# Two of a unit's 128 exponential tiles leave ScalarE's wide steps: VectorE computes them as a polynomial in the quads with convolution

### What is the reference?

```python
q = heads_of(_qz_ring(layernorm(tokens) + rx_theta))        # (image, head, 4096, 8)
scores = jnp.einsum('bhsd,bhtd->bhst', q, q) / np.sqrt(D)   # D = 8
attn = jax.nn.softmax(scores, axis=-1)
ctx = jnp.einsum('bhst,bhtd->bhsd', attn, q)
attn_out = ctx @ w_comb.T + b_comb
x1 = _ln(x + attn_out, g1, beta1)
zf = jnp.cos(x1[..., :8]) * jnp.cos(ry_theta)
h = jax.nn.relu(zf @ w1.T + b1)
t = t + _ln(x1 + h @ w2.T + b2, g2, beta2)
```

### What does the change do?

A unit now has 42 wide steps, and its last two slabs are made singly by TensorE into the shared bank `misc`, one after the other. In the quads with convolution (0 to 11) VectorE copies each out of the bank with a scaling to powers of two, and then computes 2 to that power from SBUF with ten further instructions of 128 x 512 in fp32: the nearest whole number by an added constant, the fraction, a polynomial of the sixth degree, and the whole number put into the exponent bits. In the other four quads ScalarE takes the two exponentials from the bank, each as an instruction of 128 x 512, behind its wide steps 3 and 5. Just ahead of the product of a unit's last key tile TensorE waits for the two tails. The background table and VectorE's program are re-ordered around them.

```diff
-    UNIT_STEPS = -(-SLABS // WIDE)
+    UNIT_STEPS, TAIL = divmod(SLABS, WIDE)
...
+    def tail_pe(self, pe, qd, u, i):
+
+        m, slab = self.misc, self.UNIT_STEPS * self.WIDE + i
+        t, h = divmod(slab, 4)
+        rows = slice(32 * h, 32 * h + 32)
+        m.pe_take(pe)
+        if u == 0:
+            pe.wait_ge(self.a_switched, qd * self.PARTS + self.PARTS)
+        m.pe_give(self.nc.tensor.matmul(m.bank[:], self.a[rows, t * P:(t + 1) * P], self.bst[u % 2][rows, :], start=True, stop=True))
+        self.tail_given[u] = m.p
...
+    def tail_in_dve(self, dve, i):
+        m = self.misc
+        m.dve_take(dve)
+        m.dve_give(self.nc.vector.tensor_scalar(self.e_tail[:, i, :], m.bank[:], LOG2E / HD ** 0.5, None, ALU.mult))
+        m.dve_wait_given(dve)
+
+    def tail_fraction_dve(self, dve, n, i):
+
+        v, x = self.nc.vector, self.e_tail[:, i, :]
+        st = Steps(dve, self.tail_dv, self.tail_base(n, i))
+        st.link(v.tensor_scalar(self.whole[:], x, WHOLE, None, ALU.add))
+        st.link(v.scalar_tensor_tensor(out=x, in0=self.whole[:], scalar=WHOLE, in1=x, op0=ALU.subtract, op1=ALU.subtract))
+        st.link(v.tensor_scalar(self.acc_sb[:], x, EXP2[-1], EXP2[-2], ALU.mult, ALU.add))
+        st.link(v.tensor_tensor(self.acc_sb[:], self.acc_sb[:], x, ALU.mult))
+        return st
+
+    def tail_power_dve(self, dve, st, i):
+
+        v, x, bits = self.nc.vector, self.e_tail[:, i, :], self.whole[:].bitcast(I32)
+        for c in EXP2[-3::-1]:
+            st.link(v.scalar_tensor_tensor(out=self.acc_sb[:], in0=self.acc_sb[:], scalar=c, in1=x, op0=ALU.add, op1=ALU.mult))
+        st.link(v.tensor_scalar(bits, bits, 255, 23, ALU.bitwise_and, ALU.logical_shift_left))
+        st.link(v.scalar_tensor_tensor(out=x, in0=self.acc_sb[:], scalar=1.0, in1=self.whole[:], op0=ALU.add, op1=ALU.mult))
+        assert st.n == self.TAIL_STEPS, st.n
...
+        if t == self.UNIT - 1:
+            tail_ready(u)
...
+    def tail_by_dve(self, pe, qd):
+        return lambda u: pe.wait_ge(self.tail_dv, qd * (UNITS * self.TAIL * self.TAIL_STEPS) + self.tail_base(u + 1, 0))
+
+    def tail_by_act(self, pe):
+        return lambda u: pe.wait_ge(self.misc.free, self.misc.base + (self.tail_given[u] + 1))
...
+    TAIL_AFTER = (3, 5)
+
+    def quad_act(self, act, qd, tails=None):
...
-            width = len(self.slabs(j))
-            self.nc.scalar.activation(self.e_of(j)[:], self.sc[k % self.SC][:, 0:width, :], ACT.Exp,
+            self.nc.scalar.activation(self.e[j % self.NE][:], self.sc[k % self.SC][:], ACT.Exp,
                                       scale=1.0 / HD ** 0.5).then_inc(self.exp_done, 1)
+            if tails and j in self.TAIL_AFTER:
+                i = self.TAIL_AFTER.index(j)
+                if i == 0:
+                    act.wait_ge(self.pv_done, qd * (UNITS * self.UNIT) + (u * self.UNIT + self.PV_START))
+                act.wait_ge(self.misc.full, tails(u) + i)
+                self.nc.scalar.activation(self.e_tail[:, i, :], self.misc.bank[:], ACT.Exp,
+                                          scale=1.0 / HD ** 0.5).then_inc(self.misc.free, 1)
...
                 conv.turned_dve(dve, 0)
+                at.tail_in_dve(dve, 0)
                 conv.sample_dve(dve, n + LEAD, 1, st, 2)
                 conv.turned_dve(dve, 1)
+                at.tail_in_dve(dve, 1)
                 conv.sample_dve(dve, n + LEAD, 1, st, 3)
                 conv.turned_dve(dve, 2)
                 conv.sample_dve(dve, n + LEAD + 1, 0, st, 0)
                 if with_ffn:
                     ffn.gate_norm_dve(dve, m, m, 2)
+                tail = at.tail_fraction_dve(dve, 2 * n, 0)
+                at.tail_power_dve(dve, tail, 0)
                 conv.product_dve(dve, n + LEAD, 0)
...
                     at.stage_dve(dve, qd + 1, p)
+                tail = at.tail_fraction_dve(dve, 2 * n, 1)
+                at.tail_power_dve(dve, tail, 1)
                 conv.product_dve(dve, n + LEAD, 1)
...
                     ffn.turned_dve(dve)
+                for i in range(at.TAIL):
+                    at.tail_in_dve(dve, i)
                 conv.ring_dve(dve, n + LEAD, st)
...
                 if with_ffn:
-                    ffn.second_dve(dve, m)
+                    ffn.turned_z_dve(dve)
+                tail = at.tail_fraction_dve(dve, 2 * n + 1, 0)
+                if with_ffn:
+                    ffn.chunk_dve(dve, 0)
+                at.tail_power_dve(dve, tail, 0)
+                if with_ffn:
+                    ffn.chunk_dve(dve, 2)
+                tail = at.tail_fraction_dve(dve, 2 * n + 1, 1)
+                at.tail_power_dve(dve, tail, 1)
+                if with_ffn:
+                    ffn.outcome_dve(dve, m)
...
-                for i, k in enumerate((49, 53, 70, 72, 74, 76, 77) if final else (53, 56, 72, 74, 76, 78, 79)):
+                for u, ks in ((0, (12, 16)), (1, (51, 53) if final else (55, 57))):
+                    for i, k in enumerate(ks):
+                        bg[k0 + k] = lambda p=p, u=u, i=i: at.tail_pe(pe, qd, 2 * p + u, i)
+                for i, k in enumerate((49, 56, 70, 73, 76, 78, 79) if final else (53, 59, 72, 75, 78, 80, 81)):
                     if with_ffn:
                         bg[k0 + k] = lambda m=m, i=i: ffn.item_pe(pe, m, i)
...
-                bg[k0 + 6] = lambda u=u: at.finish_pe(pe, qd * UNITS + u)
+                for i, k in enumerate((2, 4)):
+                    bg[k0 + k] = lambda u=u, i=i: at.tail_pe(pe, qd, u, i)
+                bg[k0 + 7] = lambda u=u: at.finish_pe(pe, qd * UNITS + u)
```

More of the change, by code:

```diff
@@ L38 @@
 SIN_HALF = [(-1) ** k / (2.0 ** (2 * k + 1)) / float(np.prod(np.arange(1, 2 * k + 2, dtype=np.float64))) for k in range(8)]
+LOG2E = 1.4426950408889634
+WHOLE = float(3 * 2 ** 22 + 127)
+EXP2 = (-0.6931471880312091, 0.24022650922391114, -0.05550357095292996, 0.009618056659554591, -0.001339087213000517,
+        0.0001546145159741114)
 class Steps:
@@ L727, in __init__ @@
         self.e = [sb(f"e{i}", [P, self.WIDE, CHUNK]) for i in range(self.NE)]
-        self.e_tail = sb("e_tail", [P, self.SLABS - self.WIDE * (self.UNIT_STEPS - 1), CHUNK])
-        assert (self.UNIT_STEPS - 1) % self.NE == 0 and self.QUAD_STEPS % self.SC == 0
+        self.e_tail = sb("e_tail", [P, self.TAIL, CHUNK])
+        self.whole = sb("tail_whole", [P, CHUNK])
+        self.tail_dv, self.tail_given = sem("tail_dve"), {}
+        assert self.UNIT_STEPS % self.NE == 0 and self.QUAD_STEPS % self.SC == 0
         self.acc_sb, self.rs = sb("acc_sb", [P, CHUNK]), sb("rs", [P, 16])
@@ L802, in switch_a_dve @@
         if not first:
-            used = (UNITS - 1) * self.UNIT_STEPS + self.last_slab(part) // self.WIDE + 1
+            used = (UNITS - 1) * self.UNIT_STEPS + min(self.last_slab(part) // self.WIDE + 1, self.UNIT_STEPS)
             dve.wait_ge(self.sc_ready, (qd - 1) * self.QUAD_STEPS + used)
@@ L865, in slabs, with e_of, tail_base @@
     def slabs(self, j):
-        return range(self.WIDE * j, min(self.WIDE * (j + 1), self.SLABS))
-    def e_of(self, j):
-        return self.e_tail if j == self.UNIT_STEPS - 1 else self.e[j % self.NE]
+        return range(self.WIDE * j, self.WIDE * (j + 1))
+    def e_of(self, slab):
+        j, i = divmod(slab, self.WIDE)
+        return self.e_tail[:, i, :] if j == self.UNIT_STEPS else self.e[j % self.NE][:, i, :]
+    def tail_pe(self, pe, qd, u, i):
[7 more added lines that the diff above has]
+        self.tail_given[u] = m.p
+    TAIL_STEPS = 10
+    def tail_base(self, n, i):
+        return (n * self.TAIL + i) * self.TAIL_STEPS
+    def tail_in_dve(self, dve, i):
[18 more added lines that the diff above has]
+        assert st.n == self.TAIL_STEPS, st.n
     def scores(self, pe, k):
@@ L884, in exp_for, with values @@
         u, t = divmod(g, self.UNIT)
-        return u * self.UNIT_STEPS + (4 * t + 3) // self.WIDE
-    def values(self, pe, g, qd):
+        return u * self.UNIT_STEPS + min((4 * t + 3) // self.WIDE, self.UNIT_STEPS - 1)
+    def values(self, pe, g, qd, tail_ready):
         u, t = divmod(g, self.UNIT)
@@ L894, in values @@
             pe.wait_ge(self.v_switched, qd * self.PARTS + (t // self.PART + 1))
+        if t == self.UNIT - 1:
+            tail_ready(u)
         for h in range(4):
-            j, i = divmod(4 * t + h, self.WIDE)
-            last = self.nc.tensor.matmul(self.acc[32 * h:32 * h + self.E1, :], self.v[:, t, h, :], self.e_of(j)[:, i, :],
+            last = self.nc.tensor.matmul(self.acc[32 * h:32 * h + self.E1, :], self.v[:, t, h, :], self.e_of(4 * t + h),
                                          start=(t == 0), stop=(t == self.UNIT - 1))
@@ L907, in first_scores, with quad_pe @@
             self.scores(pe, k)
-    def quad_pe(self, pe, qd, background, follows):
+    def tail_by_dve(self, pe, qd):
+        return lambda u: pe.wait_ge(self.tail_dv, qd * (UNITS * self.TAIL * self.TAIL_STEPS) + self.tail_base(u + 1, 0))
+    def tail_by_act(self, pe):
```

(66 more changed lines are left out.)

### What did one profiled run look like?

One profiled execution on the slowest core, in us unless ns is written; L12 is line 12 of the kernel. 1 busy time (PEld: TensorE's weight loads), 2 busy tenths in 40 slices (PEclk: granted clock), 3 DMA queues, 4 the chain that ended last, 5 costly groups with the idle time before them and its releaser, 6 DMA issues. The chain is left out here.

```text
span 8625.8 us, 173032 instructions
## 1 busy us (share of the span) xinstructions
PE 7447.9 (86%) x59247; PEld 2103.5 (24%) x59247; DVE 3993.2 (46%) x15307; ACT 7581.3 (88%) x6027; POOL 1124.6 (13%) x1165
## 2 busy tenths in 40 slices
PE   4555988888989999999999999999999898898966
PEld 2442222122222222222222222222222221122224
DVE  5765333333334555555555555555543332333551
ACT  1224999999999999999999999999999999999941
POOL 2552111111111111111111111111100000000000
PEclk7777999999999999999999999999999999999977
DMA  6552111111111121111112111112100000000037
GB/s 197 157 151 72 46 47 45 48 51 49 49 45 51 50 55 54 53 51 51 49 54 55 52 52 51 49 54 55 51 20 10 12 11 7 12 10 10 22 88 212
DMA packets 508076, 486.07 MB, mean 56 GB/s; under 512 B 229657, under 2 KB 411481, under 8 KB 506722
## 3 DMA queue, kind: packets, MB, share of 16 engines
q0 software_dynamic: 92880, 304.42, 12.2%
q1 hardware_dynamic: 414354, 170.70, 7.7%
HBM read 401.66 MB, written 73.33 MB: 55 GB/s over the span
## 5 line engine op out<-in xcount | busy, mean ns | idle before, releaser
L947 ACT ACTIVATE e<-sc 128x1536 f32<-128x1536 f32 x5376 | 7279.7, 1657 | 139.4 <-PE sc L878 133.9
L897 PE MATMUL acc<-e,v_cur 128*9 128x512 f32 x32256 | 4307.5, 598 | 31.3 <-DVE acc_sb L829 31.2
L878 PE MATMUL sc<-b_unit,a_cur 32*128 32x512 f16 x16384 | 2166.5, 386 | 569.2 <-ACT e L947 546.1
L878 PEld LDWEIGHTS sc<-b_unit,a_cur 32*128 32x128 f16 x16384 | 537.2, 91 | 4447.9 <-ACT e L947 4049.3
L579 POOL DMA_INDIRECT corners<-table,idx_st x873 | 837.3, 959 | 4787.1 <-ACT e L947 4488.9
L897 PEld LDWEIGHTS acc<-e,v_cur 128*9 128x9 f32 x32256 | 485.9, 88 | 978.5 <-issue 945.2
L603 DVE SCALAR_TENSOR_TENSOR val<-corners,w_st,val 128x128 f32<-128x128 f32 x2619 | 712.5, 345 | 8.1 <-DVE f_lg L1073 3.1
L829 DVE COPY acc_sb<-acc 128x512 f32<-128x512 f32 x129 | 89.0, 690 | 1024.0 <-PE acc L897 1006.6
L526 PE MATMUL cf_ps_t<-ident,cf_val 128*128 128x128 f32 x1152 | 171.5, 308 | 266.0 <-DVE cf_val L447 161.5
L501 ACT COPY cf_val_t<-cf_ps_t 128x512 f32<-128x512 f32 (+1 forms) x96 | 44.4, 479 | 387.9 <-PE cf_ps_t L526 276.0
L626 DVE TENSOR_TENSOR t_out<-misc,xt 128x128 f32<-128x128 f32 x96 | 28.0, 292 | 674.3 <-PE misc L658 674.3
(11 more groups left out here) (368 smaller groups left out, 4833.6 us busy)
## 6 DMA issues: line engine op xcount, KB each, us to landing
table<-pix SPq DMA_DIRECT2D x8, 2304.0 KB, 13.7
ew<-in_ew SPq DMA_DIRECT2D x16, 1024.0 KB, 7.9
ew<-in_ew SPq DMA_DIRECT2D x64, 256.0 KB, 6.7
corners<-table,idx_st POOLq DMA_INDIRECT x873
x_ch<-in_x SPq DMA_DIRECT2D x4, 2048.0 KB, 9.7
qn<-q SPq DMA_DIRECT2D x64, 128.0 KB
ctx<-ctx_t SPq DMA_DIRECT2D x128, 64.0 KB, 1.9
out<-e_exp SPq DMA_DIRECT2D x32, 256.0 KB, 2.1
```

What stands on the lines that cost most here:

```text
L878: last = self.nc.tensor.matmul(self.sc[k % self.SC][:, i, :], self.a[rows, t * P:(t + 1) * P], self.bst[u % 2][rows, :], start=True, stop= ...
L897: last = self.nc.tensor.matmul(self.acc[32 * h:32 * h + self.E1, :], self.v[:, t, h, :], self.e_of(j)[:, i, :], start=(t == 0), stop=(t == ...
L947: self.nc.scalar.activation(self.e_of(j)[:], self.sc[k % self.SC][:, 0:width, :], ACT.Exp, scale=1.0 / HD ** 0.5).then_inc(self.exp_done, 1)
```

### How long did it take before?

| what | value |
|---|---|
| time, median of three | 8615.09 us |
| profiled execution: its own time | 8627.62 us |
| profiled execution: span | 8625.8 us |
| ScalarE (ACT) busy | 7581.3 us, 88% |
| TensorE (PE) busy | 7447.9 us, 86% |
| VectorE (DVE) busy | 3993.2 us, 46% |
| GpSimd (POOL) busy | 1124.6 us, 13% |
| exponentials of 128 x 1536 | 5376 |
| exponentials of 128 x 1024 | 128 |

### What happened to the run time?

The kernel now needs 3.0% more time.

The changed kernel takes 8884.46 us (8870.94 to 8889.66, eight executions) against 8624.03 us for the kernel before beside it: a ratio of 1.030, 95% interval 1.0289 to 1.0311. It is 3% slower, about 260 us. The profiled execution has a span of 8878.0 us, 252 us more than before.

What follows compares the result with a forecast made beforehand. The prediction took ScalarE to set the pace where the change acts. Its terms 33 + 42 - 8 - 10 = 57 us saved gave 8558 us, range 8505 to 8625 us; faster by over 0.3% had 0.72.

Steps and rivals of the forecast that it cites:

- what VectorE's new work does to TensorE: Ahead of the convolution's product, the first of a pair's tails comes about 2 us late: 0.3 us for 32 pairs, 10 us.
- The slack that was counted on: In TensorE's table, its waits for ScalarE were to absorb most of the delay from VectorE's tails, leaving 10 us charged.
- the amount of VectorE's work: On VectorE, 22 added instructions of 128 x 512 per unit: about 13 us per unit, 54% busy becoming about 76%.
- The prediction's own way to the other side: VectorE empties the shared bank late, TensorE stands before scores: 2.5 us per unit in 64 units, 8708 us; slower 0.12.
- ScalarE's saving: The 43rd exponential dropped in 96 of 128 units: about 1.05 us of ScalarE's time each, 101 us at most.
- 33 us: Quads 0 to 3, 32 units: TensorE has 10% to spare, so the whole saving is kept, 33 us.
- the 42 us forecast: The 64 units with the feed-forward part: TensorE has 7% to spare; 0.65 us kept each, 42 us.
- 8 us were charged: The last 32 units: one ScalarE instruction becomes two, an estimated 0.25 us each, minus 8 us.

### Why was the prediction wrong?

The prediction said 8558 us, 57 us faster; the kernel took 8884 us, 260 us more than before. The kernel after the change has 42 exponentials of three tiles per unit on ScalarE; the unit's last two tiles go singly through a PSUM bank that is shared with all background work, and in quads 0 to 11 VectorE computes their exponentials. Each step by itself:

**The main cause.** TensorE's background work runs in a fixed order between the score products, and each piece goes through one shared PSUM bank that VectorE must have emptied, with the right result ready. The change made VectorE late for these pieces in the eight quads with both convolution and feed-forward part, TensorE stood in front of its next scores, and ScalarE ran dry behind it: its idle time there rose from 1.45 to 5.50 us per unit ((3778.4 - 3685.9)/64 and (4008.1 - 3656.2)/64), while its busy time fell by 0.46 us only. Those 64 units carry 230 of the 252 us by which the profiled span grew. Two causes of lateness account for 243 of the 260 us: VectorE's arithmetic, and the place of one item, the transposes of `f_zf` (the cosines of the feed-forward part). With the arithmetic left out and these transposes three steps later, the kernel took 8647 us, 18 us above the kernel before on the same chip, and quads 4 to 11 took 3774.0 us where they had taken 3778.4 us before the change.

**The step that failed: what VectorE's new work does to TensorE.** The prediction put 10 us on it, for the first of a pair's tails, and held that TensorE's waits for ScalarE would absorb the rest. Leaving the arithmetic out alone gave 147 us back. It also looked only at the arithmetic, and not at where the two bank reads of the odd unit were put. They stand between `f_ctx_t` (the attention's result for the feed-forward part, transposed at step 53) and a fixed chain of 23.4 us that ends in `f_zf` (first the ring, the norm and rotations that make the next image's queries, then the first half of the feed-forward part). The diff has the second of them at step 57 and the transposes of `f_zf` at step 72: 15 steps, at ScalarE's 1.36 us per step (2732.9/2009) 20.4 us, for 0.38 us of the tail's product, 0.87 us of its read and the start behind it, and the chain: 24.6 us. Before, the chain could start behind step 53, 19 steps ahead: 25.8 us, enough for the chain, and no wait for `f_zf` is seen there. After the change TensorE stood about 4.5 us for it in each of a quad's first three pairs; in the last, where there were 17 steps, 2.4 us. Moving one item of the table by three steps took the wait from 96.2 to 9.5 us in 3000 us of trace and gave back 70 us, or 96 us with the arithmetic gone. The wait itself was the same, 96 us, with and without the arithmetic, which shows that it was a matter of order and not of the arithmetic.

**The slack that was counted on.** The prediction took the waits of TensorE for ScalarE, 1514.3 us for the weight loads of the scores in 3000 us of trace, for slack that absorbs delays. They are many and short: 1771 of them, the longest 2.3 us, and the longest of the score products themselves 1.4 us. Scores are held in two buffers, and a delay of four microseconds is longer than any of these waits. In the place looked at, a wait of 4.61 us on TensorE became 3.63 us on ScalarE.

**TensorE's clock fell behind such a wait.** The prediction had no term for it. In the 4 us behind the wait of 4.61 us the granted clock was 0.50, the 1.2 GHz level, where the 10 us windows on either side had 1.00, the 2.4 GHz level. The Trainium skill, "TensorE: Matmul & The Clock Gate", Part 1, says that the clock has these two levels and is set by how busy the engine has been; the trace agrees. The transposes behind the wait took 401 ns each instead of 275 ns with the item moved, a value product of eight matmuls 1.90 us instead of 1.05 us, and ScalarE stood another 0.92 us before its next exponential. TensorE's busy time for the same work in quads 4 to 11 rose from 3516 to 3561 us; but with only the transposes moved it stayed at 3562 us, so that the wait for `f_zf` doesn't explain this rise alone. No run here separates what the clock cost from the waits that brought it down.

**Right: the amount of VectorE's work, wrong: what it can stand beside.** The prediction had about 13 us per unit and 76% busy. VectorE's busy time in quads 4 to 11 rose by 13.3 us per unit ((2894.7 - 2041.2)/64); the ten instructions of a tail take 6.4 us from first to last, and VectorE is 73% busy (2180 of 3000 us). The sequence of the lateness at the first product was foreseen as well (TensorE waited 1.2 us for `t_out`, the convolution's result, in three of four pairs, 22.0/18), but not that the delay is passed on to the gate's transposes, the convolution's transposes and the unit's last value product: without the even units' arithmetic the kernel took 91 us less, without the odd units' 57 us less. The same arithmetic in the kernel before, at the same places but without the added trips through the bank, cost 39 us. So VectorE's share of busy time did not set the price. The prediction's own way to the other side, 2.5 us of stall per unit for 8708 us, named the mechanism and sized it too low: the idle time grew by 4.05 us per unit.

**ScalarE's saving was sized too high.** 1.05 us per unit was counted. In quads 0 to 3, where little stood in the way, ScalarE's busy time fell by 0.88 us per unit and 0.44 us of idle time came back, so that 0.44 us was left: 14.1 us in 32 units where 33 us were forecast. In quads 4 to 11 the 42 us forecast had become a loss, and they were not to be had even without the lateness: with the arithmetic left out and the transposes moved, ScalarE's busy time there was 47.1 us less than before the change and its idle time 42.7 us more (135.2 against 92.5 us), so that 4.4 us were left. Of TensorE's waits for VectorE the largest then was for the accumulator's copy, at the start of each unit: 45.1 us in 3000 us of trace, against 6.7 us before the change. The rest of the idle time was not taken apart.

**The last four quads lost more than forecast.** 8 us were charged for splitting 128 x 1024 into two of 128 x 512, 0.25 us per unit, a figure that no row gave. Quads 12 to 14 lost 17.1 us: 0.17 us per unit more busy (1384.2/24 against 1380.1/24), and 0.54 us more idle ((1411.6 - 1384.2)/24 against (1394.5 - 1380.1)/24). The split was about right; the idle time, through the added trips of the bank, was left out. From 6700 to 7800 us TensorE now waits for ScalarE to read a tail out of the bank before it can make the next one, a wait that the kernel before doesn't have:

```profile
PE misc L890 <- ACT e_tail L1011: 21.2, 18, 1.4
```

These quads also carry the 18 us that stay when both causes are removed: with the arithmetic left out and the transposes moved, quads 0 to 3 were 14.9 us and quads 4 to 11 4.4 us shorter than before the change, but quads 12 to 14 were 15.2 us longer and the part behind them, the last quad and the experts, 18.1 us longer (8641.2 - 7863.9 against 8625.8 - 7866.6).

What stays open: why the arithmetic costs 147 to 173 us in the new table and 39 us in the old one. The time in which VectorE stood ready in front of the convolution's product (304.7 us in 52 waits before) is used up by the arithmetic in both: 4.1 us of it are left in the changed kernel and 5.6 us with the arithmetic alone added to the kernel before, but 249.5 us in 50 waits with the trips through the bank and no arithmetic. So the trips themselves take 0.9 us of it per product (5.9 against 5.0 us). That is little, but it comes on top of a slack already spent: TensorE waited 22.0 us for the product's result in the changed kernel and 6.4 us with the arithmetic in the old table. In the changed kernel the last value product also waits for the tails (18.0 us in 24 pairs, none without the even units' arithmetic), which nothing does where the arithmetic's result is unused. That these make up the difference is argued from the traces, and no run shows the shares.

### What carries over to other kernels?

When work moves from the engine that sets the pace to a "half idle" one, price it by deadlines and not by busy share: for each result that an in-order engine takes from a fixed table, count the steps between the last thing that its chain must wait for and the step that takes it, and compare with the chain's length in the trace. Here 20.4 us of table stood against 24.6 us of work, and that could be read from the diff and the trace of before (1.36 us per step, 23.2 us for the chain). The two buffers of scores in front of the pacing engine hid 1.0 us of a delay of 4.6 us; results late by one to four microseconds added 4.05 us of idle time per unit where the moved work had saved 0.46 us of busy time.

### What did the runs show of the hardware?

On VectorE the fp32 instructions of 128 x 512 from SBUF come in two prices: 427 ns for a tensor and constants (`TENSOR_SCALAR`, L911), 691 to 696 ns for two tensors (`TENSOR_TENSOR` and `SCALAR_TENSOR_TENSOR`, as L919) or for a PSUM source (L902). The Trainium skill, "VectorE: DVE Perf Modes", "The perf-mode tier table", puts fp32 in SBUF at twice the rate for `tensor_scalar` and at the single rate for `tensor_tensor`; the trace has the same order, and at this size the instruction takes 1.6 times as long, not twice. A single exponential of 128 x 1536 behind a wait takes 1.45 us, and 1.36 us of the engine in a row; taking two of 128 slabs away saved 0.88 us of ScalarE's 57.6 us per unit, 1.5%.
